# The second and third layers joined in one stream of 32 rounds, the weights changed in place piece by piece

### Which function is being tuned?

```python
def layer(x, enc_output, self_mask, cross_mask):      # second: both masks; third: one mask for all, no cross mask
    x = ln1(x + mha(x, x, x, self_mask))
    x = ln2(x + mha(x, enc_output, enc_output, cross_mask))
    ff = relu(x @ ff_w1 + ff_b1) @ ff_w2 + ff_b2
    return ln3(x + ff)

def mha(q, k, v, mask):
    Q = (q @ wq + bq).reshape(b, sq, H, DK).transpose(0, 2, 1, 3)   # K and V the same way
    scores = Q @ K.T / sqrt(DK)                                     # masked
    return (softmax(scores) @ V).transpose(0, 2, 1, 3).reshape(b, sq, D) @ wo + bo
```

### What was edited?

The two calls become one, of 32 rounds: rounds 0 to 15 are the second layer's, 16 to 31 the third layer's. There is one start of the pipeline and one end of it. The weights lie in the same on-chip buffer for both layers, and are changed in 16 pieces of 512 columns: when the last round of the second layer has used a piece, SyncE loads the new one twice, into the high and the low half (256 KB each), ScalarE rounds the high part in place, VectorE subtracts it to leave the low part, and TensorE waits for that before the first round of the third layer uses the piece. The rows of biases, gains and shifts are reloaded in seven groups in the same way; the columns of both layers are held at once. The third layer's weights are first copied within DRAM to a scratch tensor, 1 MB in each of the first four rounds. The third layer's mask is loaded at the start. The transition rounds (14 to 19) are unrolled, and a loop lies on either side (rounds 4 to 13 and 20 to 29). A load of tokens for the third layer waits for the store of the round, 16 earlier, that made them.

```diff
+class Stream:
+
+
+    def __init__(self):
+        self.in_loop = 0
+
+    def of(self, n):
+        r, by = (n.r, n.by) if isinstance(n, Back) else (n, 0)
+        return (r - by) // ROUNDS2 if isinstance(r, int) else self.in_loop
+
+    def is_last(self, n):
+
+        r, by = (n.r, n.by) if isinstance(n, Back) else (n, 0)
+        return isinstance(r, int) and r - by == ROUNDS2 - 1
+
+    def is_next(self, n):
+
+        r, by = (n.r, n.by) if isinstance(n, Back) else (n, 0)
+        return isinstance(r, int) and r - by == ROUNDS2
...
+SWAPS = dict(k1=(512, 512), q1=(0, 512), v1=(1024, 512), o1=(1536, 512), k2=(2560, 512), q2=(2048, 512),
+              v2=(3072, 512), o2=(3584, 512), w1a0=(4096, 512), w1a1=(5120, 512), w2a=(6144, 512),
+              w1b0=(4608, 512), w1b1=(5632, 512), w2b=(6656, 512), w2c=(7168, 512), w2d=(7680, 512))
+SWAP_ORDER = list(SWAPS)
+ROW_GROUPS = dict(v1=("v1",), o1=("o1",), v2=("v2",), n1=("g1", "s1", "o2"), n2=("g2", "s2", "ff"),
+                  n3=("g3", "s3"))
...
+    def swapped(self, name):
+        return self.slots + SWAP_ORDER.index(name) + 1
+
+    def sp_swap(self, sp, packed, name):
+
+        at = slice(SWAPS[name][0], sum(SWAPS[name]))
+        for part in (self.weights.hi, self.weights.lo):
+            sp.dma_start(f32(part[:, at]), packed[:, at]).then_inc(self.piece_loaded[name].sem, 16)
+
+    def act_swap(self, act, name):
+        at = slice(SWAPS[name][0], sum(SWAPS[name]))
+        act.wait_ge(self.piece_loaded[name].sem, 32)
+        act.copy(self.weights.hi[:, at], f32(self.weights.hi[:, at])).then_inc(self.hi_made.sem, 1)
+
+    def dve_swap(self, dve, name):
+        at = slice(SWAPS[name][0], sum(SWAPS[name]))
+        dve.wait_ge(self.hi_made.sem, self.swapped(name))
+        dve.tensor_tensor(self.weights.lo[:, at], f32(self.weights.lo[:, at]), f32(self.weights.hi[:, at]),
+                          ALU.subtract).then_inc(self.lo_made.sem, 1)
+
+    def pe_swapped(self, pe, name):
+        pe.wait_ge(self.lo_made.sem, self.swapped(name))
+
+    def sp_swap_rows(self, sp, rows, group):
+        for name in ROW_GROUPS[group]:
+            i = self.names.index(name)
+            sp.dma_start(self.rowv(name), rows[i:i + 1, :].broadcast_to([P, DM])) \
+              .then_inc(self.row_loaded[group].sem, 16)
+
+    def rows_swapped(self, engine, group):
+        engine.wait_ge(self.row_loaded[group].sem, 16 * len(ROW_GROUPS[group]))
+
+    def pool_add_row(self, pool, group, shift, more, made):
+
+        self.rows_swapped(pool, group)
+        pool.tensor_tensor(self.rowv(shift), self.rowv(shift), self.rowv(more), ALU.add) \
+            .then_inc(self.row_made.sem, 1)
...
+        def run(engine, body):
+
+            for r in range(FULL_FIRST):
+                body(r)
+            stream.in_loop = 0
+            with engine.Fori(FULL_FIRST, SECOND - 2) as r:
+                body(r)
+            for r in range(SECOND - 2, SECOND + 4):
+                body(r)
+            stream.in_loop = 1
+            with engine.Fori(SECOND + 4, LAST - 1) as r:
+                body(r)
+            for r in range(LAST - 1, END):
+                body(r)
+
         block = ctx.enter_context(nc.Block())
...
+            def of_layer(n, base, back):
+
+                kind = stream.of(n)
+                return kind, tokens_of(base, back + kind * ROUNDS2)
 
             def load_x(r, base, back):
                 sp.wait_ge(proj1.v_in_psum.sem, proj1.v_in_psum.at(r, 0))
+                kind, tok = of_layer(r, base, back)
+                if kind:
+                    earlier = Back(base, back + ROUNDS2)
+                    sp.wait_ge(stored.sem, stored.at(earlier, 32))
                 kit.gated(sp)
-                for part, src in ((xt.hi, x[0]), (xt.lo, x[1])):
-                    sp.dma_start(f32(part[:]), src[:, tokens_of(base, back)].rearrange(
+                for part, src in ((xt.hi, x[kind][0]), (xt.lo, x[kind][1])):
+                    sp.dma_start(f32(part[:]), src[:, tok].rearrange(
                         "(c p) t -> p c t", p=P)).then_inc(layer.x_loaded.sem, 16)
...
+                new, new_rows = room, rows[1]
                 if ok(-4):
                     store(Back(r, 4), r, 4)
+                if stream.is_last(Back(r, 4)):
+                    sp.wait_ge(norm3.rows_ready.sem, norm3.rows_ready.at(Back(r, 4), 1))
+                    layer.sp_swap_rows(sp, new_rows, "n3")
                 if ok(0) and not (isinstance(r, int) and r == 0):
                     load_context(r, r, 0)
+                if stream.is_last(Back(r, 1)):
+                    sp.wait_ge(proj2.q_in_psum.sem, proj2.q_in_psum.at(Back(r, 1), 1))
+                    layer.sp_swap(sp, new, "q2")
+                    sp.wait_ge(proj2.v_in_psum.sem, proj2.v_in_psum.at(Back(r, 1), 1))
+                    layer.sp_swap(sp, new, "v2")
+                if stream.is_last(Back(r, 3)):
+                    sp.wait_ge(ff.hidden_in_psum.sem, ff.hidden_in_psum.at(Back(r, 3), M // 2))
+                    layer.sp_swap(sp, new, "w1b0")
+                    layer.sp_swap(sp, new, "w1b1")
+                    sp.wait_ge(ff.pair_done.sem, ff.pair_done.at(Back(r, 3), 2))
+                    layer.sp_swap(sp, new, "w2b")
...
+                if stream.is_last(Back(r, -1)):
+                    sp.wait_ge(layer.copied.sem, 16 * 4)
+                    sp.wait_ge(proj1.k_in_psum.sem, proj1.k_in_psum.at(Back(r, -1), 1))
+                    layer.sp_swap(sp, new, "k1")
+                    sp.wait_ge(proj1.q_in_psum.sem, proj1.q_in_psum.at(Back(r, -1), 1))
+                    layer.sp_swap(sp, new, "q1")
+                    sp.wait_ge(proj1.v_in_psum.sem, proj1.v_in_psum.at(Back(r, -1), 1))
+                    layer.sp_swap(sp, new, "v1")
+                if stream.is_last(Back(r, 2)):
+                    sp.wait_ge(att2.out_ready.sem, att2.out_ready.at(Back(r, 2), 1))
+                    layer.sp_swap(sp, new, "o2")
+                    sp.wait_ge(ff.hidden_in_psum.sem, ff.hidden_in_psum.at(Back(r, 2), 2))
+                    layer.sp_swap(sp, new, "w1a0")
+                    layer.sp_swap(sp, new, "w1a1")
...
+                if isinstance(r, int) and r < 4:
+                    at = slice(r * STAGE_COLS, (r + 1) * STAGE_COLS)
+                    sp.dma_start(room[:, at], packed[1][:, at]).then_inc(layer.copied.sem, 16)
...
@@ -2167,7 +2335,17 @@
                 if ok(-1):
                     proj2.act_q(act, Back(r, 1), psum)
                 exp(x0_next, 2)
+                if stream.is_last(Back(r, 1)):
+                    layer.act_swap(act, "o1")
+                if stream.is_last(r):
+                    layer.act_swap(act, "k1")
+                if stream.is_last(Back(r, 3)):
+                    layer.act_swap(act, "w1a0")
                 exp(x0_next, 3)
+                if stream.is_last(Back(r, 3)):
+                    layer.act_swap(act, "w1a1")
+                if stream.is_last(Back(r, 4)):
+                    layer.act_swap(act, "w2d")
 
                 exp(x1_next, 0)
                 if ok(1):
...
                 turned(x0[1], 3)
+                if stream.is_last(r):
+                    layer.dve_swap(dve, "k1")
                 if ok(-4):
                     norm3.dve_lo(dve, Back(r, 4), stored)
...
                 turn(x1[1], 0)
+                if stream.is_next(Back(r, -1)):
+                    layer.pe_swapped(pe, "k1")
                 if ok(1):
                     pe.wait_ge(layer.x_loaded.sem, layer.x_loaded.at(Back(r, -1), 32))
...
-    phase16_full(nc, "second", between[1], ctx_split,
-            [(t["mask_self"], False, -1e20, True), (t["mask_cross"], False, -1e20, True)],
-            t["l1_packed"], t["l1_cols"], t["l1_rows"], between[2])
-    phase16_full(nc, "third", between[2], ctx_split,
-            [(t["mask_all"].unsqueeze(1), True, -3.3895e38, False), None],
-            t["l2_packed"], t["l2_cols"], t["l2_rows"], between[3])
+    phase16_full(nc, "middle", between[1:4], ctx_split,
+                 [[(t["mask_self"], False, -1e20, True), (t["mask_cross"], False, -1e20, True)],
+                  [(t["mask_all"].unsqueeze(1), True, -3.3895e38, False), None]],
+                 [t["l1_packed"], t["l2_packed"]], scratch("l2_weights", (P, 4 * STAGE_COLS)), [t["l1_cols"], t["l2_cols"]],
+                 [t["l1_rows"], t["l2_rows"]])
```

More of the change, by code:

```diff
@@ L1564, in pe_scores @@
     def pe_scores(self, pe, r, banks, b):
+        mask = self.mask[self.proj.stream.of(r)]
         if b == 0:
@@ L1651, in __init__ @@
     def __init__(self, kit, name, source, source_bank, gain, shift, gain_row, shift_row, sh,
-                 residual, rows, columns=True):
+                 residual, rows, stream, columns=True):
         sb = kit.sb
+        self.stream = stream
         self.source, self.source_bank, self.sh, self.gate = source, source_bank, sh, kit.gate
@@ L1987, in pool_setup @@
         made = 2
[L1988 to L1994, removed]
+        for m in self.masks:
```

(61 more changed lines are left out.)

210 lines of the change are left out of this document (145 added, 65 removed).

### What does the profiler show before the change?

One profiled execution on the slowest core, in us unless ns is written; L12 is line 12 of the kernel. 1 busy time (PEld: TensorE's weight loads), 2 busy tenths in 40 slices (PEclk: granted clock), 3 DMA queues, 4 the chain that ended last, 5 costly groups with the idle time before them and its releaser, 6 DMA issues. The chain is left out here.

```text
span 3670.7 us, 79460 instructions
## 1 busy us (share of the span) xinstructions
PE 3180.7 (87%) x27248; PEld 2716.9 (74%) x27248; DVE 2038.8 (56%) x4126; ACT 1938.2 (53%) x7862; POOL 1642.5 (45%) x2020
## 2 busy tenths in 40 slices
PE   8999996899999998379999999737999999956987
PEld 5998895688888887357888888626888888754664
DVE  3455553444444444346777777525677777734665
ACT  2444442333333333156777777425777777635775
POOL 1223222024444435324666666622566666662444
PEclk9999998999999999779999999957999999988999
DMA  3112112101111110311221221021111111113231
GB/s 114 50 46 66 60 37 105 60 27 35 49 49 49 49 46 18 119 40 46 60 62 58 62 62 53 25 103 38 42 55 57 57 57 57 42 33 106 85 98 55
DMA packets 192554, 213.61 MB, mean 58 GB/s; under 512 B 30209, under 2 KB 161537, under 8 KB 189697
## 3 DMA queue, kind: packets, MB, share of 16 engines
q1 hardware_dynamic: 192384, 211.40, 18.1%
HBM read 131.59 MB, written 58.72 MB: 52 GB/s over the span
## 5 line engine op out<-in xcount | busy, mean ns | idle before, releaser
L1641 ACT ACTIVATE second_stage<-second_psum,second_neg_max 128x128 f32<-128x128 f32 x1024 | 362.7, 386 | 206.7 <-DVE second_neg_max L1621 206.4
L1641 ACT ACTIVATE third_stage<-third_psum,third_neg_max 128x128 f32<-128x128 f32 x1024 | 362.6, 386 | 193.4 <-DVE third_neg_max L1621 193.1
L1641 ACT ACTIVATION_READ_ACCUMULATOR second_stage<-second_psum,second_neg_max 128x1 f32 x1024 | 231.5, 226 | 0.0
L1641 ACT ACTIVATION_READ_ACCUMULATOR third_stage<-third_psum,third_neg_max 128x1 f32 x1024 | 231.1, 226 | 0.0
L534 POOL TENSOR_TENSOR cross_ff_hidden_lo<-cross_ff_relu,cross_ff_hidden_hi 128x256 fp32r<-128x256 f32 x128 | 93.3, 730 | 288.5 <-DVE cross_ff_hidden_hi L529 288.5
L1621 DVE TENSOR_REDUCE second_neg_max<-second_psum 128x4 f32<-128x512 f32 x256 | 169.2, 684 | 53.8 <-PE second_psum L1584 51.4
L1621 DVE TENSOR_REDUCE third_neg_max<-third_psum 128x4 f32<-128x512 f32 x256 | 168.7, 682 | 41.1 <-PE third_psum L1584 40.1
L1524 ACT ACTIVATE fourth_stage<-fourth_psum,fourth_neg_max 128x128 f32<-128x128 f32 x512 | 181.7, 386 | 3.8 <-DVE fourth_neg_max L1500 3.8
L1595 PE MATMUL third_psum<-third_eye,third_stage 128*128 128x128 f32 x1024 | 165.0, 285 | 16.8 <-DVE third_p_turned_odd L1627 7.9
L1595 PE MATMUL second_psum<-second_eye,second_stage 128*128 128x128 f32 x1024 | 162.8, 283 | 14.4 <-DVE second_p_turned_odd L1627 7.4
L529 DVE CAST cross_ff_hidden_hi<-cross_ff_relu 128x256 fp32r<-128x256 f32 x128 | 45.4, 355 | 209.7 <-ACT cross_ff_relu L524 209.6
(11 more groups left out here) (438 smaller groups left out, 12548.7 us busy)
## 6 DMA issues: line engine op xcount, KB each, us to landing
second_stage<-second_a_k SPq DMA_DIRECT2D x512, 16.0 KB, 1.8
third_stage<-third_a_k SPq DMA_DIRECT2D x512, 16.0 KB, 1.8
cross_arena<-in_l0b_packed SPq DMA_DIRECT2D x6, 1024.0 KB, 4.9
self_arena<-in_l0a_packed SPq DMA_DIRECT2D x4, 1024.0 KB, 6.2
self_x_raw<-in_x_t SPq DMA_DIRECT2D x8, 512.0 KB, 3.8
self_x_rows<-in_x_rows SPq DMA_DIRECT2D x8, 512.0 KB, 3.9
self_ct_raw<-in_ctx_t SPq DMA_DIRECT2D x8, 512.0 KB, 4.3
context_hi<-self_ct_hi SPq DMA_DIRECT2D x8, 512.0 KB, 5.0
```

Of the source, the lines that this page charges most:

```text
L1641: ins = act.activation(self.sh.p_wide[:, 4 * b + t, x, :], psum[:, SCORE_BANKS[t], x * SEQ:(x + 1) * SEQ], ACT.Exp, bias=self.sh.neg_max[: ...
```

### How long did it take before?

| | |
|---|---|
| median of three runs | 3672.21 us (3661.26 to 3674.09) |
| the profiled execution | 3672.43 us, span 3670.7 us |
| mean granted TensorE clock of the profiled execution | 0.944 |
| busy over the span | PE 87%, PEld 74%, DVE 56%, ACT 53%, POOL 45% |
| ScalarE (ACT) idle before the exponentials, second / third layer | 206.7 / 193.4 us over 1024 instructions each |
| a 1 MB piece of weights, from issue to landing (cross_arena; self_arena) | 4.9 us; 6.2 us, medians |
| last store of the second layer issued | 2414.45 us |
| first load of the third layer issued | 2418.71 us |
| granted clock from 2410 to 2480 us | 0.50 |

### Faster or slower?

Run time went down by 3.4%.

The changed kernel takes 3542.0 us, the median of four runs (3541.51 to 3548.05); the kernel before, timed beside it, takes 3669.61 us. The ratio is 0.9659, with a 95% interval of 0.9637 to 0.968, which is 117 to 133 us less.

A forecast was written before the change was run, and what follows sets the result against it. TensorE was taken to bound the kernel where the change acts. From 3672.2 us, 139.0 came off for the removed stretch and 8 were added (6 changing weights, 2 start): 3541 us, range 3527 to 3562.

The forecast's parts named there:

- TensorE bounds full rounds: Stretch of full rounds: TensorE busy 38.65 of 40 us at full clock, ScalarE 29.65, VectorE 30.44.
- The removed stretch: Second layer's round 14 to third layer's last round: 933.3 us becomes 794.3 us, taking off 139.0 us.
- the mixed round: The round between the second layer's last round and the third layer's full rounds, put at 47.4 us.
- Changing the weights: 16 roundings on ScalarE and 16 subtractions on VectorE, 21 us in all over five rounds; delay put at 6 us.
- The start: Mask, columns and the copy of 4 MB at the start: 2 us added.
- The way to a slower kernel: SyncE's ordered queue brings pieces late, TensorE stands for each, clock falls to 0.5: 3682 us; chance of slower 0.02.

### Why was the prediction right?

**The main cause.** All distances here are between the cross attention's values of the second layer's round 14 and of the third layer's last round. The kernel before let the pipeline of the second layer run empty and filled it again for the third, with a barrier and a setup between. Letting it run empty and filling it costs 107.6 us: with the stream interrupted in this way, and the weights not changed, 17 rounds took 902.4 us, and uninterrupted they took 794.9 us. The barrier, the loading and splitting of 4 MB of weights and the zeroing cost another 30.9 us: before, the same stretch took 933.3 us. Changing the weights in place gives 3.7 us back, and the stretch is 798.6 us long. But for rounding, 107.6 + 30.9 - 3.7 is the 134.7 us that the two profiles show; the parts are differences of the same marks, so they add up by construction. How they divide rests on one profiled execution of each kernel. In whole times the interrupted stream without a change of weights, timed on another chip, takes 102 to 111 us more than the single run of the uninterrupted one, and 16 to 32 us less than the kernel before. With 3.1 us more in the setup of the merged phase and 0.7 in its first rounds it is 131 us, inside the 117 to 133 us that the timed runs give; the medians are 3669.6 and 3542.0 us, 127.6 us apart, against 131 forecast.

**TensorE bounds full rounds.** It was said to be busy 38.65 of 40 us at full clock, so that rounds of the two layers would join at 47.9 and 46.8 us each. The changed kernel's full rounds have it busy 39.17 of 40 us, and its rounds 18 to 30 average 46.9 us (2491.98 to 3054.59 us), the first of them still with steps of the change in it. This held.

**The removed stretch.** The forecast took two marks 933.3 us apart, replaced what lay between by 17 rounds from the rows, 794.3 us, and so took off 139.0 us. With no change of weights these rounds measured 794.9 us, so 138.4 us come off. This held to 0.6 us, because the sum was made of whole rounds and the mark at either end was one that both kernels have. Most of the 0.6 us is the mixed round, put at 47.4 us, which took 47.9. It did not need to know how the 139 us divide.

**Changing the weights.** Put down at 6 us, it measured 3.7. The mechanism was right: the 32 loads alone cost 0.1 us, the 16 roundings and subtractions alone 3.6. Together these steps are 22 us of work in the changed kernel, and a sixth of it is felt. Most of that, 2.4 us, falls into the one round in which three subtractions stand in a row on VectorE, for 3.09 us; that round is 49.3 us long instead of 46.8. The Trainium skill ("TensorE: Matmul & The Clock Gate", Architectural detail: the array is 16× 32×32, not 1× 128×128) says that ScalarE and VectorE take their instructions strictly in order; the run with the steps alone agrees: TensorE's waits for VectorE's evictions of the turned softmax, which stood behind the subtractions, rose by 1.8 us, and it never waited for a piece of weights. The 3.7 us were not traced beyond that.

**The start.** The mask, the columns and the copy were put down at 2 us. The profiled execution has 3.1 us more from the first load to the first values and 0.7 us more in the first 14 rounds. Without the change of weights, with only its loads and with only its steps, the setup has the same loads, and the same distance was 30.8, 31.8 and 32.0 us against 33.0 in the changed kernel and 29.9 before. With the pipeline interrupted it was 32.0 and, without the change of weights, 32.3. So the setup is longer by 1 to 3 us, and no run isolates which of its loads costs it. The 0.7 us are no cost of the copy: these 14 rounds took 736.7 us in the run with the copy and the loads alone, 736.8 us in the one without either, and 739.0 us before. Taken together, setup and first rounds lasted 767.6 to 772.6 us in the six profiled executions with a merged phase, against 768.9 us before, so the runs neither confirm nor refute the 2 us.

**What was luck.** Against the two profiles the change of weights was put 2.3 us too high and the start 1.7 us too low, and the two nearly cancel. The parts outside the sum were 6.6 us longer in the profiled execution after than in the one before, and the kernel before, put at 3672.2 us, was timed at 3669.6 beside the changed one. That 3541 and 3542.0 us agree to 1 us is therefore partly chance; that the gain is 130 us or nearly so is not.

**The way to a slower kernel.** It was that SyncE's one queue brings the pieces late and TensorE stands for each at half clock, 3682 us. The loads land ahead of their use: ScalarE sat idle before none of the 16 roundings, TensorE waited for none of the pieces, in the transition the granted clock stays at 1.00, and the loads alone cost 0.1 us.

**What was not known at the time.** How the 139 us divide was guessed only afterwards, and wrongly: for the interrupted stream I expected 80 to 98 us above the changed kernel, and measured 111.9. I had taken the idle stretch between the layers, some 36 us, for the setup's cost and added 10 us of overlap. With no weights to load, removing the barrier and the setup gave only 30.9 us. And with the weights loaded in the drain it gave 24.0 (933.3 - 909.3), so 6.9 us of loading and splitting were then on the path.

### What carries over to other kernels?

Price a joined pipeline between two marks that exist before and after, one full round before the seam and the last round of the next part, and fill the stretch with measured rounds: that gives the gain without a theory of the drain. Where a pipeline's full rounds are bounded by one engine and it is several rounds deep, the drain and the filling can be worth more than the setup (107.6 against 30.9 us here), so removing the barrier alone leaves most of it. A piece of on-chip data that has nearly a round between its last and its next use can be replaced at a part of the time of its steps (3.6 of 22 us here) on engines that are not the bound; its loads cost 0.1 us here. The round with three subtractions in a row had 2.4 of the 3.7 us, so it may pay to spread such steps; no run tried it.

### What did the runs show of the hardware?

The clock falls in the drain even without a barrier. In the interrupted run without a change of weights TensorE was busy 53.8 of 90 us in the drain, at a mean clock of 0.78; three windows of that run, as the pipeline empties and starts again:

```profile
2400.00:2410.00 10.00, 7.28 (x56) 6.65 (x57) 2.30 (x5) 3.32 (x7) 7.08 (x9) 1.00 0.07 23
2410.00:2420.00 10.00, 2.40 (x14) 1.72 (x12) 1.71 (x5) 0.00 (x0) 6.45 (x7) 0.66 0.17 58
2420.00:2430.00 10.00, 6.86 (x29) 6.21 (x29) 1.38 (x1) 3.32 (x7) 2.54 (x2) 0.50 0.23 79
```

After a stretch in which TensorE was busy 2.4 of 10 us it works at 1.2 GHz (0.50). Within this stretch it had stood idle for 7.44 us, to 2419.01 us, until GpSimd's part of a norm was done. In the joined stream it stays at 2.4 GHz (1.00) from 1800 to 3090 us. The Trainium skill ("TensorE: Matmul & The Clock Gate", Part 1: The HAM clock gate) knows the same two levels, and half rate for an idle engine; the rows agree. How much of the 107.6 us is the clock no run isolates.

A subtraction on VectorE between tiles in on-chip memory took 2.6 times as long where it overlapped an addition on GpSimd. In the changed kernel, in the order of their starts:

```profile
2467.86 0.81 DVE L2058 TENSOR_TENSOR middle_w_lo<-middle_w_lo,middle_w_hi 128x512 fp32r<-128x512 f32 x1
...
2468.20 1.60 POOL L1734 TENSOR_TENSOR middle_y_rows<-middle_y_rows,middle_rows 128x512 f32<-128x512 f32 x1
2468.60 1.76 DVE L2058 TENSOR_TENSOR middle_w_lo<-middle_w_lo,middle_w_hi 128x512 fp32r<-128x512 f32 x1
...
2470.28 0.68 DVE L2058 TENSOR_TENSOR middle_w_lo<-middle_w_lo,middle_w_hi 128x512 fp32r<-128x512 f32 x1
```

Three equal instructions take 0.81, 1.76 and 0.68 us. The middle one overlaps an addition on GpSimd for 1.2 us, the first for 0.5 us. The median of the 16 subtractions is 0.68 us. The longest round of the transition holds these three. That GpSimd is the reason is read from the overlap and was not isolated.
